# The order of two products on TensorE in the first attention phase of a two-layer transformer kernel

## What was changed

In `t_l0b`, the values product of pair (s - 3) // 2 is placed ahead of the output projection of pair (s - 5) // 2, where both fall in the same step s.

```diff
                 for s in range(LEAD - 1, BLK + 4):
                     if LEAD <= s < BLK and s % 2 == 0:
                         key_scores(s // 2, d_bank(at, later(s_job(s))), d_bank(at, later(s_job(s + 1))))
+                    if s >= 3 and s % 2 == 1 and (s - 3) // 2 < 2 * NB:
+                        k = (s - 3) // 2
+                        pe.wait_ge(vs_ready, at("vs", k // 2 + 1 - NB))
+                        dst = d_bank(at, later(av_job(k)), later(s_job(2 * k + 1)) + 1)
+                        attention_out(dst, k).then_inc(d_full, 1)
                     if s >= 5 and s % 2 == 1 and (s - 5) // 2 < 2 * NB - L0B_LATE:
                         k = (s - 5) // 2
                         if k == 0:
                             m_bank(at)
                         pe.wait_ge(d_done, at("d_done", later(av_job(k)) + 1))
                         project_out(k, wout_sb)
-                    if s >= 3 and s % 2 == 1 and (s - 3) // 2 < 2 * NB:
-                        k = (s - 3) // 2
-                        pe.wait_ge(vs_ready, at("vs", k // 2 + 1 - NB))
-                        dst = d_bank(at, later(av_job(k)), later(s_job(2 * k + 1)) + 1)
-                        attention_out(dst, k).then_inc(d_full, 1)
                 if at.section == ROUTED:
                     finish_l0b(at)
```

## What the kernel has to compute

```python
dots = jnp.einsum('bhnd,bhmd->bhnm', f_q, f_k)
qn = jnp.linalg.norm(f_q, axis=-1, keepdims=True)
kn = jnp.linalg.norm(f_k, axis=-1, keepdims=True)
attn = dots / (qn * kn.transpose(0, 1, 3, 2) + COS_EPS)
out = jnp.einsum('bhnm,bhmd->bhnd', attn, f_v)
out = out.transpose(0, 2, 1, 3).reshape(b, n, h * d)
return out @ W_out + b_out
...
x = x + jnp.tanh(g_xattn[0]) * _L0_xattn_ref(_layernorm(x, axis=-1), ctx_1024, ctx_1024, ...)
```

## The kernel as it stood

| | us |
|---|---|
| median of 3 runs | 2607.2 (2603.13 to 2613.38) |
| the profiled execution, its own time | 2606.93 |
| its span in the trace | 2605.3 |
| TensorE matmuls busy | 2198.6 (84%) |
| TensorE weight loads busy | 1801.7 (69%) |
| VectorE busy | 1733.6 (67%) |
| ScalarE busy | 1540.2 (59%) |
| GpSimd busy | 1172.2 (45%) |

### Its profile

One profiled execution on the slowest core, in us unless ns is written; L12 is line 12 of the kernel. 1 busy time (PEld: TensorE's weight loads), 2 busy tenths in 40 slices (PEclk: granted clock), 3 DMA queues, 4 the chain that ended last, 5 costly groups with the idle time before them and its releaser, 6 DMA issues.

```text
span 2605.3 us, 58817 instructions
## 1 busy us (share of the span) xinstructions
PE 2198.6 (84%) x17578; PEld 1801.7 (69%) x17578; DVE 1733.6 (67%) x4109; ACT 1540.2 (59%) x4488; POOL 1172.2 (45%) x1375
## 2 busy tenths in 40 slices
PE   4678888888887888858997899999999999999995
PEld 2566666666666666647996777777777777777774
DVE  4466777676776677643334677787777777777873
ACT  3466666666666665622334767676766666677760
POOL 3244444444444444431224555455555555555541
PEclk9799999999999999978998899999999999999996
DMA  2644344343443333337774011101111111111121
GB/s 80 182 114 114 114 114 114 110 110 113 113 110 100 106 101 97 104 93 212 229 231 116 21 30 40 36 24 36 40 40 40 40 36 38 30 40 37 22 27 41
DMA packets 326350, 221.13 MB, mean 85 GB/s; under 512 B 31328, under 2 KB 303776, under 8 KB 326304
## 3 DMA queue, kind: packets, MB, share of 16 engines
q1 hardware_dynamic: 310848, 173.62, 24.4%
q0 software_dynamic: 14368, 46.42, 6.6%
q10 hardware_dynamic: 1088, 0.52, 0.1%
HBM read 189.80 MB, written 34.22 MB: 86 GB/s over the span
## 4 chain that ended last, share of the span: by engine, by line
PE 31%; issue 30%; POOL 19%; DVE 9%; ACT 5%; DMA 4%; SPq 1%; POOLq 1%; DVEq 0%; ACTq 0%
POOL xs L828 5%; PE PD L1824 4%; PE PM L1833 4%; POOL v_sb L803 3%; PE PA L1985 3%; POOL rst L767 3%; PE PD L2105 2%; PE PA L2119 2%; PE PD L2119 2%; DMA ws<-cw_rows 2%; PE PD L1854 2%; POOL er L916 2%; PE PD L1748 1%; DVE nw L1239 1%; DVE v_sb L1244 1%
## 5 line engine op out<-in xcount | busy, mean ns | idle before, releaser
L916 POOL TENSOR_TENSOR er<-er,rrc 128x480 f32<-128x480 f32 x256 | 259.1, 1017 | 403.4 <-DVE rrc L1406 403.4
L1076 ACT ACTIVATE er<-er,nmx 128x120 f32<-128x120 f32 x1024 | 389.2, 385 | 59.2 <-DVE nmx L1363 58.2
L1024 ACT ACTIVATE er<-er,zk 120x128 f32<-120x128 f32 x1024 | 307.4, 387 | 140.3 <-DMA er<-scratch 139.9
L1824 PE MATMUL PD<-pT_hid,v_sb 120*64 120x128 f32 x3840 | 283.8, 296 | 43.9 <-DVE pT_hid L1304 25.8
L1824 PEld LDWEIGHTS PD<-pT_hid,v_sb 120*64 120x64 f32 x3840 | 225.7, 147 | 76.3 <-DVE pT_hid L1304 27.9
L1833 PE MATMUL PM<-wout_sb,oT 128*128 128x128 f32 x1024 | 161.2, 309 | 111.7 <-DVE oT L1323 111.7
L1833 PEld LDWEIGHTS PM<-wout_sb,oT 128*128 128x128 f32 x1024 | 138.7, 212 | 127.4 <-DVE oT L1323 116.4
L803 POOL TENSOR_TENSOR v_sb<-v_sb,rkh 120x1024 f32<-120x1024 f32 x64 | 119.7, 1902 | 219.9 <-DVE sel L1547 210.4
L1304 DVE SCALAR_TENSOR_TENSOR pT_hid<-er,PD 120x512 f32<-120x512 f32 x256 | 167.0, 683 | 64.9 <-ACT er L1024 40.3
L1076 ACT ACTIVATION_READ_ACCUMULATOR er<-er,nmx 128x1 f32 x1024 | 195.6, 191 | 0.0
L1359 DVE TENSOR_TENSOR er<-PD,mask_sum 128x480 f32<-128x480 f32 x256 | 164.2, 641 | 24.4 <-PE PD L1855 22.6
(11 more groups left out here) (314 smaller groups left out, 6144.6 us busy)
## 6 DMA issues: line engine op xcount, KB each, us to landing
er<-scratch SPq DMA_DIRECT2D x256, 240.0 KB, 4.3
ab<-scratch SPq DMA_DIRECT2D x256, 128.0 KB, 3.0
ws<-w_all POOLq DMA_DIRECT2D x74, 384.0 KB, 3.5
ws<-cw_rows SPq DMA_DIRECT2D x64, 256.0 KB, 4.8
xs_in<-xs SPq DMA_DIRECT2D x75, 128.0 KB, 3.3
ys<-ys_sb SPq DMA_DIRECT2D x74, 128.0 KB, 2.3
x_in<-x_kept SPq DMA_DIRECT2D x17, 256.0 KB, 2.6
x_in<-x SPq DMA_DIRECT2D x16, 256.0 KB
```

The costliest lines, as they stand in the source:

```text
L916: pool.tensor_tensor(blk, blk, rrc[:, n % RING, :].unsqueeze(2).broadcast_to([128, HB, SC]), ALU.mult).then_inc(pnorm, 1)
L1024: last = nc.scalar.activation(row, row, ACT.Tanh, bias=zk[:, head:head + 1])
L1076: last = nc.scalar.activation(row, row, ACT.Exp, bias=nmx[:, n % RING, i:i + 1], scale=-1.0, accum_out=rsm[:, n % RING, i:i + 1])
L1824: last = pe.matmul(dst[64 * (i % 2):64 * (i % 2) + 64, (i // 2) * S:(i // 2 + 1) * S], v_sb[:, b, h * DH:(h + 1) * DH], pT[:, (2 * k + i % ...
```

## Forecast, written ahead of the run

The prediction took TensorE to set the pace in the first attention phase once the load wait ends. One values product of 1.5 us in 15 groups saves 23 us: 2607 - 23 = 2584 us, range 2566 to 2602 us.

## Timing with the edit

The kernel needs nearly the same time, 0.42% less.

| | us | against before |
|---|---|---|
| before, 12 runs | 2609.9 (2602.5 to 2616.0) | 1 |
| after, 12 runs | 2598.9 (2590.4 to 2606.3) | 0.9958 (0.9943 to 0.9972) |

What follows compares the result with a forecast made beforehand.

Steps and rivals of the forecast that it cites:

- TensorE stands still before the first two projections of a group: First attention phase: TensorE waited 86.0 us in 35 waits over 14 groups, about 6.1 us a group, before output projections.
- The change adds no work and no wait in the order of things: First attention phase: no added work or wait, as VectorE makes these probabilities just before the product the projection waits for.
- Pair 1's gain is swallowed: At VectorE's next product, behind statistics that waited 4.19 us for a load: an earlier values product doesn't move that load.
- pair 2's is kept: Pair 2's values product moves ahead of the second wait, so TensorE is one values product further on when it ends.
- Behind the load TensorE sets the pace: After the second wait: one values product costs 1.09 to 1.98 us, taken as 1.5 us in 15 groups, 23 us.
- The strongest way to slower: Longer pause before pair 1's projection, clock 0.71 through 8 us: 2.1 us a group against 1.5, about 2616 us; slower 0.06.

## Afterwards

### Why the prediction had the direction right and the size wrong

It said 2584 us (2566 to 2602); the kernel took 2598.9 us, 0.9958 of before (0.9943 to 0.9972). The time lies in the range and on the forecast side, but 11 us were gained where 23 were forecast. The gain is 0.42%, so it also ended just within 0.5%, which had been given 0.30, and not beyond it, which had been given 0.64. In what follows, VectorE's product is the one into `oT`, by which it scales the values product of a pair of blocks; the load is that of the next group's inputs, which VectorE waits for ahead of pair 1's product.

- **TensorE stands still before the first two projections of a group, and the next pair's values product can run there.** Right. After the change, pair 1's values product ran inside the first wait and pair 2's ahead of the load. VectorE's wait for values products fell from 34.4 to 6.2 us over the 14 middle groups.
- **The change adds no work and no wait in the order of things.** Right for the order: the instructions are the same in number.
- **Pair 1's gain is swallowed, since VectorE's next product stands behind a load; pair 2's is kept.** Right for pairs 1 to 3: pair 1's product of VectorE ended 18.0 us after the group's start in both kernels, pair 2's and pair 3's 0.7 us sooner. The last group, which loads nothing and for which the sum put nothing down, gained 2.75 us. Of the 8.7 us between the two traced executions, 4.2 come from the 14 middle groups and 2.75 from the last one, so that the time fell into the range is in part luck.
- **Behind the load TensorE sets the pace, one values product further on, worth 1.5 us in each of 15 groups.** This is the step that failed. In the 14 middle groups of the trace it was worth 0.3 us each: pair 4's product of VectorE came no sooner (29.18 us after the group's start, against 29.06), and the last pair's 0.1 us sooner. Three things stand behind the load, and with the change alone the first two took the gain:
  - *The low clock.* With the values products done earlier, TensorE stands still for 2.9 us a group just ahead of the projection behind the load, against 1.9 us before, and in 10 of 14 groups that projection began at half clock, against 1 of 14 before. Between VectorE's products of pairs 1 and 4 the time at half clock rose from 2.0 to 4.6 us a group, which costs 1.3 us by estimate, as much as the moved product is worth (1.09 us).
  - *The load of the last pair's scales.* The program starts it only when VectorE's product of pair 5 is done. That of pair 6 did come 1.3 us sooner, but pair 5's only 0.1 us, so the last product had to wait: VectorE's wait for loads of scales rose from 11.0 to 27.9 us over 14 groups, 1.2 us a group, about as much as the forecast was too high.
  - *The wait for GpSimd.* VectorE's product of pair 4 stands behind the input normalisation, and that behind GpSimd's statistics. With the change alone this wait did not grow (9.5 us before, 8.4 after, over 14 groups). Where extra products kept the clock up it came last: 20.5 us in the new order, against 12.5 in the old one.

  Taking away the low clock or the waits alone did not bring the gain back. With extra products of TensorE in the pauses, which kept the clock up, the old order took 2602.8 us and the new one 2590.1: by ratios to the kernel before, the order was worth 10 us (uncertain by 6). With the normalisation moved behind pair 5's product, which took away the wait for GpSimd and filled that for the last scales, they took 2589.2 and 2591.3 us: worth 2 us by ratios (uncertain by 7). With both they took 2584.1 and 2571.3 us, 0.9915 and 0.9849 of before: worth 17 us (uncertain by 6). That is near the 19 us that 15 groups at 1.09 us and the last one at 2.75 us make. So one values product is worth about 1 us a group once nothing else binds behind the load, not 1.5. The main cause of the missing half is the low clock behind the longer pause, with a further wait of VectorE next in line that holds when the clock is lifted. That the clock is an own cause is shown most plainly with the normalisation out of the way: there the extra products saved the new order 0.79% (0.9928 to 0.9849, 21 us) and the old one 0.22% (0.9937 to 0.9915, 6 us), a difference of 15 us, uncertain by 9.
- **The strongest way to slower was a low clock behind one longer pause.** It named the right thing and priced it at 2.1 us a group, for 2616 us. By the estimate above it came in at 1.3 us a group. It was not set against the gain in the sum, only told as an extreme; at half of it the sum would have been near the measured time. The group that the prices were read from was also the only one of the 14 in which the projection behind the load began at half clock before the change.

The Trainium skill, in "TensorE: Matmul & The Clock Gate", section "HAM oscillation — how this bites in real kernels", tells of a kernel whose waits for loads let TensorE's clock fall to half, so that each burst of work begins slow, and advises to do all the steps of one tile before the next wait for a load. This case's trace agrees with the first part: the projection behind the load took 2.08 us at half clock, against 1.16 us at full. No run here shows the second.

What stays open: the 17 us with both edits are clear of the 2 us, but not of the 11 us of the change alone (6 us more, uncertain by 7), so that lifting both brings the missing part back is likely and not shown. No run took away the wait for the scales without that for GpSimd, so which of the two holds the gain when the clock is up is argued from traces, each of one execution. And 4 us of the 11 that were gained can't be put down to single groups, as the two profiled executions differ by 8.7 us and the 12 runs of the changed kernel spread over 16 us.

### What to carry to other kernels

Work moved out of a stretch on TensorE and ahead of a fixed wait leaves a longer pause right before that stretch (2.9 us against 1.9 here): read the granted clock of what follows the wait, before and after, and charge half of the added time at the lower level against the gain. When a chain has one fixed wait (a load), look down the same engine's queue for the next one (here statistics from another engine, and a further load whose start hangs on an earlier product), since a gain in front of it goes into the queue and not to the end. Where two such limits stand side by side, test the change with both lifted: lifting one at a time said 10 and 2 us here, lifting both 17, each uncertain by 6 or 7. And see whether the one group that prices are read from is like the others.

### What the runs showed that was not expected

Useless work can pay: 7 extra products a group on TensorE, with nobody reading them, made the kernel before faster by 0.28% (0.9972 of its time, 0.9959 to 0.9985) and, with the normalisation moved, the changed kernel by 0.79%. The granted clock over the whole program rose with them, from about 0.935 to 0.955 in the kernel before. And the largest gain came from a side edit: moving the input statistics to later steps on VectorE took the changed kernel to 2548.1 us, 0.9774 of before (0.9752 to 0.9795), and the kernel before to 2564.7 us, 0.9824 (0.9802 to 0.9845). Pair 1's product then waits for no load, and in the changed kernel ended 12.5 us after the group's start instead of 18.0.
